# Selective scan: decays exponentiated into SBUF, and the scan's two inputs both in SBUF

### Which function is being tuned?

```python
def step(h, inputs):
    d_t, B_t, C_t, u_t = inputs
    dA = jnp.exp(d_t[:, :, None] * A)
    h = h * dA + (d_t * u_t)[:, :, None] * B_t[:, None, :]
    y_t = jnp.einsum('bdn,bn->bd', h, C_t)
    return (h, y_t)
...
_, ys = jax.lax.scan(step, h0, seq)
```

### Which lines change?

The first two areas of the ring (those in XN and XNT) become the target of the exponentials, used in turn; the ring of the spread input has the other five. The exponential of a tile waits until the scan two tiles before has ended (the first two wait for the zeros of their area). TensorE refills a PSUM area when the exponential that reads it has ended. VectorE's scan reads both of its inputs from SBUF, and the zeros are set in the two SBUF areas.

```diff
--- before.py
+++ after.py
@@ -1063,7 +1063,7 @@
 
 
 
-    UNITS, PER, DEEP = B * IC, 8, 3
+    UNITS, PER, DEEP, KEPT = B * IC, 8, 3, 2
     TILES = UNITS * PER
     with ExitStack() as ctx:
         sb = lambda name, shape, dt=F32: ctx.enter_context(nc.sbuf_tensor(name, shape, dt))
@@ -1072,8 +1072,9 @@
         flat = lambda a: a.rearrange("p b d -> p (b d)")
         ring = [flat(m.XN[:]), m.XNT[:], flat(m.O[:]), flat(m.masked_cos[:]), flat(m.masked_sin[:]),
                 flat(m.pos_bias[:, 0:H // 2, :]), flat(m.pos_bias[:, H // 2:, :])]
+        ring = [a.rearrange("p (s i t) -> p s i t", s=2, i=4) for a in ring]
+        ring, kept = ring[KEPT:], ring[:KEPT]
         R = len(ring)
-        ring = [a.rearrange("p (s i t) -> p s i t", s=2, i=4) for a in ring]
         Ys = [sb(f"Ys{k}", [128, 2, PAIRS]) for k in range(2)]
         decay = [ctx.enter_context(nc.psum_tensor(f"decay{k}", [128, 2, 4, S], F32)) for k in range(DEEP)]
         Y = ctx.enter_context(nc.psum_tensor("Y", [128, 4, 2, PAIRS], F32))
@@ -1115,9 +1116,7 @@
             def multiply(k):
                 b, c, side, q = place(k)
                 if k >= DEEP:
-                    pe.wait_ge(scanned, k - DEEP + 1)
-                else:
-                    pe.wait_ge(zeroed, DEEP)
+                    pe.wait_ge(decayed, k - DEEP + 1)
                 for i in range(4):
                     for s in range(2):
                         g = 2 * side + s
@@ -1196,8 +1195,13 @@
             for k in range(TILES + 19):
                 if k < TILES:
                     act.wait_ge(multiplied, k + 1)
-                    x = decay[k % DEEP][:, :, :, 1:S].rearrange("p s i t -> p (s i) t")
-                    nc.scalar.activation(x, x, ACT.Exp).then_inc(decayed, 1)
+                    if k >= KEPT:
+                        act.wait_ge(scanned, k - KEPT + 1)
+                    else:
+                        act.wait_ge(zeroed, k + 1)
+                    nc.scalar.activation(kept[k % KEPT][:, :, :, 1:S].rearrange("p s i t -> p (s i) t"),
+                                         decay[k % DEEP][:, :, :, 1:S].rearrange("p s i t -> p (s i) t"),
+                                         ACT.Exp).then_inc(decayed, 1)
                 if k % 16 == 8 and 0 < k // 16 < B:
                     place_c(k // 16)
                 if k >= 15 and (k - 15) % 8 == 0 and (k - 15) // 8 < UNITS:
@@ -1207,8 +1211,8 @@
 
         @block.vector
         def _(dve):
-            for k in range(DEEP):
-                nc.vector.memset(decay[k][:, :, :, 0:1], 0.0).then_inc(zeroed, 1)
+            for k in range(KEPT):
+                nc.vector.memset(kept[k][:, :, :, 0:1], 0.0).then_inc(zeroed, 1)
             for k in range(TILES):
                 n = k // PER
                 out = h[n % 2][:, k % PER * T:(k % PER + 1) * T]
@@ -1216,7 +1220,7 @@
                 dve.wait_ge(fed, k + 1)
                 if n >= 2 and k % PER == 0:
                     dve.wait_ge(summed, n - 1)
-                nc.vector.tensor_tensor_scan(out, decay[k % DEEP][:].rearrange("p s i t -> p (s i t)"),
+                nc.vector.tensor_tensor_scan(out, kept[k % KEPT][:].rearrange("p s i t -> p (s i t)"),
                                              ring[k % R].rearrange("p s i t -> p (s i t)"), 0.0, ALU.mult,
                                              ALU.add).then_inc(scanned, 1)
```

### Where does the old version spend its time?

The page is one execution under the profiler, slowest core; times in us unless marked ns, Lnnn a source line. Parts: engine busy times, 40 slices in busy tenths (PEclk is TensorE's granted clock), DMA queues, the critical chain, the costliest instruction groups (busy, mean ns, idle before and its releaser), DMA issues. The chain is left out here.

```text
span 1390.8 us, 29830 instructions
## 1 busy us (share of the span) xinstructions
PE 1114.5 (80%) x12054; PEld 800.1 (58%) x12065; DVE 850.9 (61%) x1500; ACT 529.5 (38%) x1322; POOL 570.0 (41%) x382
## 2 busy tenths in 40 slices
PE   5568898898887898999547598689476899866895
PEld 2158787887875454545336255545366454543695
DVE  6577888888884476366713476567512676755233
ACT  2433434434431363255114164156133565612121
POOL 4169988989864702210157310020434201000432
PEclk9656988888878599999869799699688998987998
DMA  2099687778855200000075100000365000000793
GB/s 105 0 207 216 196 214 206 203 208 211 204 168 198 65 1 1 0 1 2 1 201 182 33 2 1 1 1 1 116 199 185 1 2 1 1 1 23 259 302 99
DMA packets 74232, 139.75 MB, mean 100 GB/s; under 512 B 8129, under 2 KB 28369, under 8 KB 73745
## 3 DMA queue, kind: packets, MB, share of 16 engines
q1 hardware_dynamic: 70128, 129.67, 32.8%
q0 software_dynamic: 3968, 8.18, 1.6%
HBM read 128.06 MB, written 14.82 MB: 103 GB/s over the span
## 5 line engine op out<-in xcount | busy, mean ns | idle before, releaser
L658 ACT ACTIVATE shifted_a<-scores,nmax_a 128x128 f32<-128x128 f32 x768 | 208.5, 387 | 85.7 <-DVE nmax_a L624 85.7
L1125 PE MATMUL decay<-delta,A_pairs 32*128 32x127 f32 x2048 | 178.6, 335 | 49.2 <-DVE small_pack L1219 18.9
L1200 ACT ACTIVATE decay<-decay 128x1016 f32<-128x1016 f32 x128 | 128.7, 1010 | 197.8 <-PE decay L1125 197.8
L1125 PEld LDWEIGHTS decay<-delta,A_pairs 32*128 32x128 f32 x2048 | 155.5, 235 | 69.6 <-DVE small_pack L1219 23.6
L624 DVE TENSOR_REDUCE nmax_a<-scores 128x4 f32<-128x512 f32 x192 | 123.6, 686 | 108.3 <-PE scores L563 105.9
L361 POOL TENSOR_TENSOR rstd<-ve,neghalf 128x4 f32<-128x4 f32 x30 | 31.5, 1051 | 281.7 <-DVE ve L347 281.7
L630 DVE COPY PTs_a<-PT 128x512 f32<-128x512 f32 x192 | 123.6, 681 | 4.6 <-PE PT L571 4.6
L571 PE MATMUL PT<-mamba_pack,shifted_a 128*128 128x128 f32 x768 | 114.1, 293 | 4.3 <-DVE PTs_a L630 2.7
L1460 POOL DMA_INDIRECT results<-xs_s x76 | 73.0, 960 | 104.2 <-DVE xs_s L1632 96.6
L571 PEld LDWEIGHTS PT<-mamba_pack,shifted_a 128*128 128x128 f32 x768 | 88.5, 149 | 36.8 <-issue 20.1
L247 PE MATMUL norm_ps<-identb 128*128 128x512 bf16 x180 | 59.6, 446 | 52.2 <-DVE ve L347 51.5
(11 more groups left out here) (395 smaller groups left out, 2238.3 us busy)
## 6 DMA issues: line engine op xcount, KB each, us to landing
pos_bias<-du_rows SPq DMA_DIRECT2D x72, 256.0 KB, 4.9
small_pack<-L3f_w SPq DMA_DIRECT2D x15, 768.0 KB, 5.0
XN<-du_rows SPq DMA_DIRECT2D x38, 256.0 KB, 5.1
XNT<-du_rows SPq DMA_DIRECT2D x38, 256.0 KB, 4.8
O<-du_rows SPq DMA_DIRECT2D x36, 256.0 KB, 4.9
masked_cos<-du_rows SPq DMA_DIRECT2D x36, 256.0 KB, 4.9
masked_sin<-du_rows SPq DMA_DIRECT2D x36, 256.0 KB, 4.8
small_pack<-L2f_w SPq DMA_DIRECT2D x15, 514.0 KB, 5.0
```

The costliest lines, as they stand in the source:

```text
L658: t = nc.scalar.activation(shifted[u % 4][:, j, :], scores[u % 4][:, j, :], ACT.Exp, scale=-1.0, bias=nmax[:, u % 4, j:j + 1])
L1125: t = nc.tensor.matmul(decay[k % DEEP][:, s, i, 1:S], A_pairs[strip, c, 4 * q + i, :, :].rearrange("p j n -> p (j n)"), delta[strip, c, b ...
L1200: nc.scalar.activation(x, x, ACT.Exp).then_inc(decayed, 1)
```

### What were the times without the change?

| | before |
|---|---|
| median of 3 executions | 1407.34 us (1396.89 to 1410.18) |
| profiled execution: time / span | 1392.82 us / 1390.8 us |
| TensorE busy | 1114.5 us (80%) |
| VectorE busy | 850.9 us (61%) |
| ScalarE busy | 529.5 us (38%) |
| GpSimd busy | 570.0 us (41%) |
| mean granted TensorE clock | 0.848 of full speed |

### Faster or slower?

The kernel now needs 15.1% more time.

| | before | after |
|---|---|---|
| median | 1406.58 us (4 runs, 1396.89 to 1410.18) | 1617.71 us (4 runs, 1614.51 to 1620.12) |
| ratio to before | | 1.151, 95% interval 1.1468 to 1.1552 |
| profiled execution: time / span | 1392.82 / 1390.8 us | 1618.91 / 1617.2 us |
| first to last start of a scan | 84.1 to 414.1 us | 84.5 to 631.7 us |
| one tile (that stretch / 127) | 2.60 us | 4.31 us |

The kernel is 15% slower, and the scan stage is where it happened: from the start of the first scan to that of the last, a tile takes 1.71 us more on average, and the 127 steps between 128 tiles make 217 us. The medians lie 211 us apart, the two profiled executions 226 us.

What follows compares the result with a forecast made beforehand. No engine was taken as full before; after, scan and GpSimd multiply taking turns would bound the scan stage. 1407 + 240 (turns) + 6 (handing over) gave about 1653 us; predicted 1650, range 1610 to 1690.

Steps and rivals of the forecast that it cites:

- the multiply's turn: Scan stage: GpSimd's spread multiply, taking turns with the scan, adds 2.31 us to each tile.
- the handing over: Scan stage: passing between scan and multiply may add some 0.05 us a tile, 6 us.
- The bound before: Scan stage: no engine full; VectorE idles 45.6 us for exponentials as TensorE's PSUM refills wait for scans; the change removes that.
- The new conflict: Scan stage: scan and GpSimd multiply, both reading SBUF, take turns; 4.47 us a tile, 572 us instead of 332, +240 us.
- The evidence used: Right after the scan: four VectorE SBUF multiplies took 6.10 us, 684 to 2489 ns, beside GpSimd multiplies of 2.03 and 2.44 us.
- The mis-sized term: Scan stage, cost of a tile: 2.16 + 2.31 = 4.47 us, plus some 0.05 us for handing over.
- The scan's term: Scan stage: VectorE's scan takes 2.16 us of each tile's sum.
- the forty tiles: Middle 100 us of the scan stage before the change: forty tiles pass, 2.50 us each.
- The stage's 332 us: Scan stage before the change: 128 tiles from 84.1 us to the last scan's end at 416.4 us.
- the layers behind the scan: Stages after the scan stage: claimed to stay as they are, adding nothing.
- The other side: Scan stage: port stays free for GpSimd, no turns, 2.31 us a tile, about 1387 us; faster by over 1% 0.09.
- Room elsewhere: Scan stage: TensorE, ScalarE and transfers have room in 4.47 us a tile; the ring of five does not limit.

### Why was the prediction right, and which term was off?

The forecast was 1650 us, range 1610 to 1690; the measured 1617.71 us lies inside, near its low end. The mechanism was right; the multiply's turn and the handing over were together sized 27 us too large.

*The bound before.* The forecast said that no engine was full in the scan stage and that VectorE lost time waiting for exponentials, because TensorE could not refill a PSUM area until its scan had ended; the change would remove that wait. The waiting went from 45.6 us to none, but scans that take 4.37 us leave the exponentials time in any case. The better sign is the changed kernel with GpSimd's multiply left out: 14.1 us of the waiting were left, the tile fell to 2.32 us, and the kernel took 1370.5 us, 35 us less than before in one run. What the looser waits would bring with the multiply still running and no conflict was not tried.

*The new conflict.* The main cause of the measured outcome, as forecast: the scan, now reading both of its inputs from SBUF, and GpSimd's multiply, which reads SBUF, run one after the other instead of side by side. A tile takes 4.31 us, a scan's 2.15 us plus a multiply's 2.15 us, where it took 2.60 us. It is shown by changing one operand's place alone: with the ring shortened and the decays left in PSUM the kernel took 1400.7 us; with the scan's decay input then read from SBUF, from two areas of zeros, which are set once, 1624.0 us in one run. That turns are taken, rather than both slowed, is shown by the first overlap of the stage, where the multiply that began 0.15 us ahead of the scan kept its 2.35 us and the scan took 4.34 us, and by halving the multiply, which took 1.09 us off the tile. With the multiply left out, a scan with both inputs in SBUF took 2.27 us again. The Trainium skill states the rule in "SBUF — State Buffer", section "Who interferes with whom": a VectorE instruction with two SBUF inputs contends with a GpSimd instruction that reads SBUF, as its second input comes through the read interface that both share; section "SBUF: two separate sides" adds that it is held for the whole instruction. The traces here agree: over the whole stage the ends of scans and multiplies alternate, about 2.15 us apart.

*The evidence used.* The forecast read the conflict from four gating products of SBUF tensors behind the scan, the shortest at 684 ns and the longest at 2489 ns. The two short ones (0.69 and 0.68 us) began before GpSimd's multiplies, the two long ones (2.49 and 2.48 us) lay beside them. What that other line of the same kernel showed carried over to the scan.

*The mis-sized term.* The sum was 2.16 us for the scan plus 2.31 us for the multiply plus 0.05 us for handing over, 4.52 us a tile. The scan's term was right (2.15 us). The multiply's turn measured 2.15 us, and no handing over shows on top of it. The 2.31 us was about the pace of GpSimd's multiplies when nothing blocked them (starts 2.30 us apart at the head of the stage); in turns its first part appears to pass while it waits, as its record begins about 2.2 us before its turn does. Together that is 0.21 us too much, 27 us over 128 tiles. A smaller slip is the forty tiles that the forecast counted in 100 us of the stage before: they include tiles cut by the edges, as a scan started every 2.54 us there and every 2.60 us over the whole stage, not every 2.50 us. The stage's 332 us, from which the sum set out, do not hang on it. The stretch between the last scan's end and the gating products also shrank, from 13.5 to 9.4 us, 4 us that the forecast didn't have. 1653 less 27 less 4 gives 1622 us, 4 us from the measured time. That closeness is finer than the executions allow: the layers behind the scan, said to stay as they are, took 960.8 us from the first gating product on in the profiled execution before and 973.9 us after, and 974.9 us in that with the short ring alone, so these 13 us are not shown to come from the change.

*The other side.* The way out named was that nothing takes turns, at 1387 us. It did not come: no scan that began while GpSimd multiplied ran free.

*Room elsewhere.* TensorE, ScalarE, the transfers and the ring of five were said not to limit. Right: the ring alone changed the time by -0.4% (interval -0.8% to 0.0%); after the change ScalarE's exponentials waited 408 us in all for scans to end, and the transfers' share of the middle stretches fell from about 0.80 to between 0.43 and 0.46.

### What carries over to other kernels?

Before moving an operand of a VectorE instruction from PSUM to SBUF, look at what GpSimd runs beside it: if the instruction then has two SBUF inputs and GpSimd reads SBUF, add the two durations, here 2.15 and 2.15 us, instead of taking the larger. A doubled duration of an unchanged instruction, on two engines at once, both at 100% busy, was here waiting shown as work; compare each end with the other engine's end to find the real lengths. A short overlap of the same kind elsewhere in the trace is a cheap test, as the gating products were here.

### What did the runs show of the hardware?

The loss is in no column of waits: the profile counts the blocked time of both engines as busy, 2.2 us in each record.

Not every GpSimd instruction takes turns with a VectorE instruction that has two SBUF inputs. In the trace before, a GpSimd memset, which only writes SBUF, is recorded wholly inside a gating product, 0.33 us within 0.69 us, and the product took no longer than the 0.68 us of the next one:

```profile
429.96 0.69 DVE L1035 TENSOR_TENSOR du<-du,gate 128x512 f32<-128x512 f32 x1 [13.54 <-PEq L1068]
430.06 0.33 POOL L788 MEMSET run_on<- 128x272 f32 x1
```

This is one short overlap, the same in all six traces; no run tried a long write.

TensorE had less work in the same time, and its granted clock was lower. In the middle of the stage it was 0.84 of full speed before, with TensorE busy 90 us of 100, and 0.57 to 0.64 after, with 66 to 70 us; from 84 to 120 us it was 0.50 after, the lower of the two levels, 1.2 GHz, with 16 us of 36 busy (start:end, length, busy PE, PEld, DVE, ACT, POOL, then granted clock, DMA share, GB/s):

```profile
84.00:120.00 36.00, 15.96 (x156) 13.61 (x158) 35.53 (x9) 8.15 (x8) 36.00 (x10) 0.50 0.55 137
400.00:500.00 100.00, 70.38 (x1144) 61.76 (x1135) 100.00 (x24) 25.50 (x32) 100.00 (x24) 0.57 0.46 123
```

The mean of TensorE's products d*A went from 335 to 409 ns (before, then after: busy us, mean ns of one, then idle us before them and what ended it). It did not set the pace here: TensorE sat idle for 128 us before these products, mostly until exponentials had ended, which themselves waited for scans.

```profile
L1125 PE MATMUL decay<-delta,A_pairs 32*128 32x127 f32 x2048 | 178.6, 335 | 49.2 <-DVE small_pack L1219 18.9 <-DVE decay L1211 15.7 <-DVE h L1219 12.9
L1124 PE MATMUL decay<-delta,A_pairs 32*128 32x127 f32 x2048 | 243.4, 409 | 128.0 <-ACT XN L1202 63.6 <-ACT XNT L1202 48.8 <-PEq L856 15.5
```
